# The last tile of a transformer block: the expert path on the 64 rows that are new

## The edit

For the last tile `old` is 64, for every other tile 0. Of the last tile the transposes take only rows 64 to 127 of the coefficients as weights and the matching 64x64 corner of the identity as the streamed operand, `weights` works on 64 of 128 columns of each of the 8 blocks, `experts_out` takes 64 columns of wT as weights, and `result` works on partitions 64 to 127. The number of instructions, their order and the waits stay.

```diff
--- before.py
+++ after.py
@@ -428,6 +428,10 @@
         picked = sb("picked", [128, PH])
         picked_sum = sb("picked_sum", [128, 1])
         heads_one = sb("heads_one", [128, 1])
+
+        def old_rows(t):
+
+            return NB * 128 - N if t == NB - 1 else 0
 
         def rows_at(t):
 
@@ -955,19 +959,21 @@
 
                 def weights(t):
 
-                    p, cols = t // 2, slice(t % 2 * 128, t % 2 * 128 + 128)
+                    old = old_rows(t)
+                    p, cols = t // 2, slice(t % 2 * 128 + old, t % 2 * 128 + 128)
                     dve.wait_ge(q["coefT_ps"], t + 1)
                     dve.wait_ge(q["silu_ready"], 2 * p + 2)
                     if t:
                         dve.wait_ge(q["out_ps"], t)
-                    dve.tensor_tensor(wT[:, :, :], silu2[:, p % 2, :, cols],
-                                      ps_u[:, :, :].rearrange("p b (m w) -> p (b m) w", m=HM),
+                    dve.tensor_tensor(wT[:, :, old:128], silu2[:, p % 2, :, cols],
+                                      ps_u[:, :, :].rearrange("p b (m w) -> p (b m) w", m=HM)[:, :, old:128],
                                       ALU.mult).then_inc(q["wT_ready"], 1)
 
                 def result(t):
                     dve.wait_ge(q["hxb_ready"], t + 1)
                     dve.wait_ge(q["out_ps"], t + 1)
-                    dve.tensor_tensor(hr[:, t % 2, :], out_bank(t)[:, 0:D], hr[:, t % 2, :],
+                    old = old_rows(t)
+                    dve.tensor_tensor(hr[old:128, t % 2, :], out_bank(t)[old:128, 0:D], hr[old:128, t % 2, :],
                                       ALU.add).then_inc(q["res_ready"], 1)
 
                 def body(j, u, has):
@@ -1557,8 +1564,8 @@
                             pe.wait_ge(q["rest_ready"], t + 1)
                         for m in range(NE // 128):
 
-                            i = pe.matmul(ps_u[:, m // 4, (m % 4) * 128:(m % 4 + 1) * 128],
-                                          src[:, m * 128:(m + 1) * 128], ident[:, :],
+                            i = pe.matmul(ps_u[:, m // 4, (m % 4) * 128 + old:(m % 4 + 1) * 128],
+                                          src[old:128, m * 128:(m + 1) * 128], ident[old:128, old:128],
                                           start=n == 0 and m % 4 == 0, stop=n == len(sources) - 1 and m % 4 == 3,
                                           is_transpose=True)
                     i.then_inc(q["coefT_ps"], 1)
@@ -1567,8 +1574,10 @@
                     if t == 0:
                         pe.wait_ge(w_b3, 32)
                     pe.wait_ge(q["wT_ready"], t + 1)
+                    old = old_rows(t)
                     for m in range(NE // 128):
-                        i = pe.matmul(out_bank(t)[:, 0:D], wT[:, m, :], up[:, m, :], start=False, stop=m == NE // 128 - 1)
+                        i = pe.matmul(out_bank(t)[old:128, 0:D], wT[:, m, old:128], up[:, m, :],
+                                      start=False, stop=m == NE // 128 - 1)
                     i.then_inc(q["out_ps"], 1)
 
                 steps(pe, body, NA, 2, 1)
```

## What the kernel has to compute

```python
# x: 64 images -> 37 tokens each (36 patches and a class token), D = 256
h = tokens(x)                                     # (64, 37, 256)
h = h + attention(layernorm(h))
u = layernorm(h)
# product-key experts: 4 heads, 8 picked of 1024 experts each
sc, ix = top_k(einsum('btphn,hkpn->pbthk', u @ Wq, keys), 8)
scores, idx = best 8 of the 8 x 8 sums of sx and sy, per head
w = silu(einsum('btd,bthkd->bthk', u, down_embed[idx])) * softmax(scores)
experts_states = einsum('bthk,bthkd->btd', w, up_embed[idx])
mlp = (silu(u @ Wg + bg) * (u @ Wu + bu)) @ Wd + bd
out = h + mlp + experts_states
```

## The kernel as it stood

| | before |
|---|---|
| time, median of 3 runs | 629.75 us |
| time of the profiled execution | 630.73 us |
| its span in the trace | 628.6 us |
| TensorE (PE) busy | 601.5 us, 96% |
| VectorE (DVE) busy | 549.1 us, 87% |
| ScalarE (ACT) busy | 390.3 us, 62% |
| mean granted TensorE clock | 0.989 of full |

### Profiler output for the unedited kernel

The page is one execution under the profiler, slowest core; times in us unless marked ns, Lnnn a source line. Parts: engine busy times, 40 slices in busy tenths (PEclk is TensorE's granted clock), DMA queues, the critical chain, the costliest instruction groups (busy, mean ns, idle before and its releaser), DMA issues.

```text
span 628.6 us, 16238 instructions
## 1 busy us (share of the span) xinstructions
PE 601.5 (96%) x6184; PEld 541.1 (86%) x6184; DVE 549.1 (87%) x1104; ACT 390.3 (62%) x698; POOL 261.4 (42%) x448
## 2 busy tenths in 40 slices
PE   5699999999999999889989999999999999999997
PEld 3678888888888888678979999999999999999986
DVE  5868888888888889798699999999999999999993
ACT  2543635445354454557687888787877778876760
POOL 1557666666656667853123222323333232212220
PEclk9879999999999999989999999999999999999999
DMA  8871221312213121002835555566554655454550
GB/s 227 260 269 54 60 98 51 99 54 59 94 51 100 53 68 31 9 10 48 197 68 117 109 118 113 108 126 126 111 112 103 123 118 103 99 106 100 117 117 14
DMA packets 28521, 62.82 MB, mean 100 GB/s; under 512 B 3800, under 2 KB 14600, under 8 KB 27832
## 3 DMA queue, kind: packets, MB, share of 16 engines
q0 software_dynamic: 7776, 28.32, 23.9%
q1 hardware_dynamic: 19816, 33.49, 17.3%
q10 hardware_dynamic: 880, 0.36, 0.3%
HBM read 28.97 MB, written 4.85 MB: 54 GB/s over the span
## 4 chain that ended last, share of the span: by engine, by line
PE 83%; DVE 8%; ACT 5%; issue 1%; DMA 1%; POOL 1%; SPq 0%; DVEq 0%; ACTq 0%; POOLq 0%
PE ps_o L1571 9%; PE ps_s L1379 5%; PE ps_s L227 5%; PE ps_s L226 5%; PE ps_s L225 5%; PE ps_yl L1407 4%; PE ps_x L1414 3%; PE ps_o L1468 3%; PE ps_s L1358 3%; PE ps_s L1560 3%; PE ps_o L1537 3%; PE ps_o L1475 3%; PE ps_o L1539 3%; PE ps_o L1538 3%; PE ps_yl L1422 3%; PE ps_o L1370 2%
## 5 line engine op out<-in xcount | busy, mean ns | idle before, releaser
L704 POOL DMA_DIRECT2D coef<-pair x36 | 31.2, 873 | 167.4 <-DVE pair L941 127.3
L667 POOL TENSOR_TENSOR diag<-nident,mx 112x448 bf16<-112x448 f32 x88 | 87.4, 1015 | 28.5 <-DVE mx L813 28.5
L1274 ACT ACTIVATE epair<-pair,neg_lse 128x1024 f32<-128x1024 f32 x76 | 85.5, 1149 | 21.5 <-DVE coef L941 16.0
L928 DVE TENSOR_TENSOR pair<-sims 128x2048 f32<-128x2048 f32 x38 | 86.8, 2285 | 0.0
L1153 ACT ACTIVATE kT<-ps_x,bk 128x112 f32<-128x112 f32 x44 | 13.2, 350 | 103.3 <-PE ps_x L1414 103.3
L1571 PE MATMUL ps_o<-up,wT 128*128 128x256 f32 x288 | 65.3, 379 | 1.5 <-DVE wT L963 1.5
L1571 PEld LDWEIGHTS ps_o<-up,wT 128*128 128x128 f32 x288 | 53.4, 190 | 8.2 <-issue 1.7
L813 DVE TENSOR_REDUCE mx<-ps_s 112x4 f32<-112x448 f32 x88 | 50.0, 612 | 2.8 <-PE ps_s L1361 1.9
L941 DVE SCALAR_TENSOR_TENSOR coef<-pair,best,epair 128x1024 f32<-128x1024 f32 x38 | 48.6, 1280 | 0.9
L225 PE MATMUL ps_s<-hfT_hi,wu_lo 128*128 128x256 f32 (+1 forms) x160 | 48.2, 301 | 0.9 <-ACT upp L1246 0.9
L941 DVE SCALAR_TENSOR_TENSOR pair<-pair,best,epair 128x1024 f32<-128x1024 f32 x38 | 48.7, 1282 | 0.0
(11 more groups left out here) (178 smaller groups left out, 1918.4 us busy)
## 6 DMA issues: line engine op xcount, KB each, us to landing
coef<-pair POOLq DMA_DIRECT2D x36, 512.0 KB, 5.2
coef<-coef POOLq DMA_DIRECT2D x18, 512.0 KB, 4.6
xT<-in_xT SPq DMA_DIRECT2D x22, 336.0 KB, 4.4
xin<-in_x SPq DMA_DIRECT2D x22, 336.0 KB, 4.8
hx<-h_dram SPq DMA_DIRECT2D x19, 128.0 KB, 2.2
hr<-h_dram SPq DMA_DIRECT2D x19, 128.0 KB, 2.0
h_dram<-h SPq DMA_DIRECT2D x21, 111.0 KB
out<-hr SPq DMA_DIRECT2D x18, 128.0 KB, 2.9
```

The costliest lines, as they stand in the source:

```text
L667: pool.tensor_tensor(diag[0:C, heads, :], nident[:, :].unsqueeze(1).to_broadcast([C, HB, C]), mx[:, heads].unsqueeze(2).to_broadcast([C, H ...
L928: dve.tensor_tensor(pair[:, heads, :, :], sims[:, t % 2, 0, heads, 0:XR].unsqueeze(3).to_broadcast([128, 2, XR, NK]), sims[:, t % 2, 1, he ...
L1274: act.activation(epair[:, n % 2, :, :], pair[:, n, :, :], ACT.Exp, bias=neg_lse[:, n:n + 1]).then_inc(q["epair_ready"], 1)
```

## Measured

Change in run time: -0.32%.

The changed kernel took 628.12 us (median of 20 runs, 626.05 to 629.17) against 629.65 us for the kernel before (20 runs, 627.76 to 632.89). The ratio is 0.9968, 95% interval 0.9958 to 0.9979: 0.32% less, about 2.0 us, by the ratio, and 1.5 us by the medians. The profiled execution's span is 626.0 us (628.6 before), at a mean clock of 0.989 in both.

The account below looks back on a forecast made before the run. The prediction took the last tile's unoverlapped chain of waits at the end as what the change acts on: 629.75 - 0.54 (weighing) - 0.05 (last product) = 629.1 us, transposes saving 0. It named 629.0 us, range 627.1 to 630.3.

Parts of the forecast that it names:

- The change acts on a bare chain at the end: Last tile's transposes (3.51 us), weighing (1.23), last product (3.73) and final sum (0.42) overlap nothing; cuts come off one for one.
- The weighing falls to 0.69 us: VectorE's weighing in the last tile, halved from 1024 to 512 elements per partition, goes from 1.23 us, saving 0.54 us.
- The last product and the final sum keep their time: At the last tile's end, the product still streams 256 columns, saving 0 to 0.1 us; the final sum saves 0.
- The transposes most likely save nothing: Last tile's 32 transposes keep 128 weight columns, which set the pace at 110 ns each; likeliest saving 0.
- the other case: Rival for the last tile's transposes: at the key folding's 58 ns each they save 1.7 us more; chance 35 in 100.
- Weights for the same 64 rows might not be loaded behind the running transpose: Slower side for the last tile's transposes: 165 ns each, 1.8 us more in all, ending at 631.0 us.
- the likeliest case: Last tile's transposes save 0, the weighing 0.54 us and the last product 0.05 us, giving 629.1 us.
- its rival: Last tile's transposes run at 58 ns each and save 1.7 us more, giving 627.5 us; chance 35 in 100.

## Afterwards

### Why the prediction was right in its outcome and wrong in its main term

The main cause of the 1.9 us: the last tile's 32 transposes, which nothing overlaps, went from 110 to 62.5 ns each when they took 64 rows and streamed 64 columns of the identity in place of 128 and 128. That is 1.36 us (3.51 to 2.15 in the chain of waits), 70% of the gain. Made ten times over, the wide set took 34.95 us and the narrow one 20.07, and the device times were 661.26 and 647.76 us with nothing else changed between the two. With only these transposes put back to their full width, once each, and all else of the change kept, they showed 3.51 us again and the kernel took 0.9988 of the time before (interval 0.9971 to 1.0004), while with the whole change it takes 0.9968 (0.9958 to 0.9979); these two intervals overlap.

- *The change acts on a bare chain at the end, so that each cut comes off the span.* Right. The four steps shrank by 1.93 us in sum, the stretch from the first to the last by the same 1.93, and the ratio of the times (0.9968) says 2.0.
- *The weighing falls to 0.69 us, by the line through 0.42 us for 256 elements per partition and 1.23 us for 1024.* Right: 0.70, a saving of 0.53.
- *The last product and the final sum keep their time.* Right: 3.73 to 3.68 and 0.42 to 0.43 us. The product still streams 256 columns; halving its weight columns gave 0.05 us. Halving the partitions of the final sum gave none.
- *The transposes most likely save nothing, because the key projection, a product with 128 weight columns and 112 streamed columns, also goes at 110 ns, and so the weights set the pace.* This step failed: it put the term at nothing, and it measured 1.36 us. Of plain products it may hold: made as plain f32 products with the identity, the same operands went at 112 ns an instruction at full clock, whether the rows, the streamed columns or both were halved (no run took weight columns away there). It doesn't carry over to transpose mode, which stands at nearly the same 110 ns for another reason. With half of the weight columns taken away, the wide transposes still took 109 ns each; halving the rows and streamed columns took them to 62.7. Two forms with equal pace had been read as having the same limit.
- *In the other case, at the 58 ns of the key folding, they would save 1.7 us more.* This was given 35 in 100 and is close to what happened, with the term over-sized by 0.3 us, but the price was near by luck. The row was a plain product that alternates between two halves of the rows. Plain products of the same form that stay in one half, made here of the coefficients and the identity, took 112 ns an instruction at full clock. The transposes, in one half too, have a limit of their own near 62 ns: with 32 rows and 32 streamed columns they stayed at 61.7 ns, and with 64 weight columns in place of 128 (64 rows, 64 streamed columns) they fell to 56.7.
- *Weights for the same 64 rows might not be loaded behind the running transpose, at 165 ns each.* It didn't happen in transpose mode: 62.5 ns.
- *Chances.* The time, 628.12 us, lay in the range of 627.1 to 630.3 us and within 0.5% of the time before. The range held the likeliest case and its rival alike, so that the time came out right with the likelier case wrong. The sum without any gain of the transposes comes to 629.16 us (it was given as 629.1, and 629.0 was named); with the 1.36 us taken off it would be 627.8, 0.3 us below the time measured.

What was shown of the transposes, then, is that in this mode the pace is the longer of two things: one near 109 ns for 128 rows and 128 streamed columns and at most 57 ns for 64 and 64, and another tied to the 128 weight columns, near 62 ns and the same for 32 and 64 rows. That the first is the streaming and the second the loading of the weights is the natural reading, since fewer weight columns shortened the second and left the first, but no run measured a load alone. No run narrowed rows and streamed columns apart in transpose mode either, so that it is the columns of the two which cost 109 ns stays an inference. In the Trainium skill, the page "TensorE: Matmul & The Clock Gate", section "LDWEIGHTS (loading the stationary operand)", says that a load's time goes by its columns and not by the rows; the transposes' lower limit agrees (61.7 ns at 32 rows, 62.7 at 64). Its figure is columns over 1.2, 107 ns for 128 columns. The plain products' 112 ns in one half of the rows is near that; the transposes' 62 ns is not, and there the measurement decides.

### What to carry to other kernels

Ask of a small matmul which operand paces it before cutting one: f32 transposes gave up 43% of their time (110 to 62.5 ns) when their 128 rows and 128 streamed columns were halved, and plain f32 products with 128 weight columns gave up none (112 ns an instruction at full clock with either or both halved). Don't take the pace of one mode as a price in the other, even where the two show the same nanoseconds. At the bare end of a kernel, where each engine waits for the one before, the few rows that are computed twice or never stored are worth removing, as every nanosecond of the chain counts there; elsewhere first see that the step is on the chain.

### What the runs showed of the hardware that wasn't expected

- The granted clock didn't follow from TensorE being busy alone. Through 35 us of wide transposes, and through 71 us of plain products with either rows or streamed columns halved, it stayed at 1.00. With both halved as plain products, with matmuls and weight loads busy throughout, it fell to 0.50 (1.2 GHz) some 4 us after they began and stayed there for the rest of the 133 us, at 213 ns an instruction. With 32x32 transposes it fell after about 4 us too. With 20 us of the change's own narrow transposes it stood at 1.00 to their end and fell in the wait for VectorE behind them, and the last product then took 5.28 us in place of 3.68. The change's single set lasts 2.15 us, and the clock stayed at 1.00 through its last product; with ten times as many narrow transposes ahead of that product, 1.6 us went back.
- The cost of a plain f32 product with 128 weight columns didn't follow its size. With 64 rows and 64 streamed columns it took 58 ns an instruction when the instructions alternated between the two halves of the rows, in the kernel before, and 112 ns when all used the same half, at a clock of 1.00 both times (no run changed the halves alone); 128 rows with 64 streamed columns, and 64 rows with 128, took 112 ns too. A plain f32 product is two instructions, so the same operands in the same half cost 3.6 times as much as plain products (224 ns) as in transpose mode (62.7 ns).
